# The fourth layer's expert network on tokens sorted by expert

### What does this kernel compute?

```python
def _L3_ffn_ref(hidden_states, gate_w, w_gate, w_up, w_down, sw_gate, sw_up, sw_down, shared_gate_w):
    x = hidden_states
    logits = jnp.einsum('bsh,eh->bse', x, gate_w)
    probs = jax.nn.softmax(logits, axis=-1)
    top_w, top_i = jax.lax.top_k(probs, K)
    top_w = top_w / jnp.sum(top_w, axis=-1, keepdims=True)
    onehot = jax.nn.one_hot(top_i, E, dtype=x.dtype)
    combine = jnp.einsum('bsk,bske->bse', top_w, onehot)
    g = jnp.einsum('bsh,ehi->besi', x, w_gate)
    u = jnp.einsum('bsh,ehi->besi', x, w_up)
    h = jax.nn.silu(g) * u
    expert_out = jnp.einsum('besi,eih->besh', h, w_down)
    moe_out = jnp.einsum('besh,bse->bsh', expert_out, combine)
    sh = jax.nn.silu(x @ sw_gate) * (x @ sw_up)
    shared_out = sh @ sw_down
    shared_gate = jax.nn.sigmoid(x @ shared_gate_w)
    return moe_out + shared_out * shared_gate
```

### What was edited?

The fourth layer calls a new stage, `stage_routed`. The shared expert keeps the old way (6 chunks of 128 inner columns, three split products each). For the eight experts, the 2,048 pairs of token and choice are counted per expert, each expert's pairs are placed in whole tiles of 128, and at most 23 tiles arise. A table made by 16 small matrix products gives the token and the destination of each slot. GpSimd gathers each tile's rows from a scratch in device memory, TensorE turns them, multiplies them in plain float32 by the weights of the tile's expert (chosen by a register that TensorE reads), turns the inner rows and multiplies by the weights down; GpSimd scatters the results to a second scratch, from which they are loaded back, weighed, added, turned and added to `xT`. All weights of the eight experts are loaded into one buffer. Four half-chunks of the shared expert run among the tiles, its products down behind them. Buffers of earlier stages are released sooner, and semaphores are cleared and freed between stages.

```diff
+    def stage_routed(l, name):
+        NCH = -(-L3_SH // P)
+        ET, JW = 2 * NT // P + NE - 1, 24
+        GU, DN = CH * 2 * EH, 2 * C
+        PER = GU + DN
+        RING = 4
+        EARLY_CH = 4
+        EXTRA = {3: (4, 0), 8: (4, 1), 13: (5, 0), 18: (5, 1)}
...
+            we = sb("we", [P, NE * PER])
...
+            eo = sb("eo", [P, RING, C])
...
+            ps_g = st.enter_context(nc.psum_tensor(name + "ps_g", [P, 2, HALF], F32))
+            ps_u = st.enter_context(nc.psum_tensor(name + "ps_u", [P, 2, HALF], F32))
+            ps_y = st.enter_context(nc.psum_tensor(name + "ps_y", [P, CH, 2, HALF], F32))
+            ps_x, ps_e, ps_h, ps_o = ps_y[:, 0, 0, :], ps_y[:, 0, 1, :], ps_y[:, 1, 0, :], ps_y[:, 1, 1, :]
...
+                def load_expert(e):
+                    sp.dma_start(we[:, e * PER:(e + 1) * PER], io[name + "_we"][e]).then_inc(ld_we, 16)
...
+                sp.dma_start(wgate[:, :, :], io[name + "_gate"]).then_inc(s["ld_gate"], 16)
+                sp.dma_start(rank[:, :, :], io["rank"]).then_inc(s["ld_gate"], 16)
+                load_gu(0)
+                load_gu(1)
+                sp.dma_start(plan[:, :], io["plan"]).then_inc(s["ld_plan"], 16)
+                load_gu(2)
+                load_gu(3)
+                for e in range(NE):
+                    load_expert(e)
+                load_dn(0)
+                load_dn(1)
+                load_gu(4)
+                load_gu(5)
+                load_dn(2)
+                load_dn(3)
+                for n in range(RING):
+                    sp.wait_ge(s[f"placed{n}"], 16 * len(range(n, ET, RING)))
+                for q in range(4):
+                    for k in range(2):
+                        first = k * NT + 2 * q * P
+                        sp.dma_start(rows[k][:, 2 * q:2 * q + 2, :],
+                                     chosen_dram[first:first + 2 * P, :].rearrange("(a p) d -> p a d", p=P)) \
+                            .then_inc(s[f"back{q}"], 16)
+                load_dn(4)
+                load_dn(5)
...
+            @block.gpsimd
+            def _(pool):
+                def gather(j):
+                    need(pool, s["xt_done"], j - RING + 1)
+                    pool.indirect_dma_start(out=xrows[:, j % RING, :], out_offset=None, in_=tok_dram,
+                                            in_offset=bass.IndirectOffsetOnAxis(ap=tokeni[:, j:j + 1], axis=0),
+                                            bounds_check=NT - 1, oob_is_err=False).then_inc(s[f"gathered{j % RING}"], 16)
+
+                def place(j):
+                    pool.wait_ge(s["eo_ready"], j + 1)
+                    pool.indirect_dma_start(out=chosen_dram, out_offset=bass.IndirectOffsetOnAxis(ap=sloti[:, j:j + 1], axis=0),
+                                            in_=eo[:, j % RING, :], in_offset=None,
+                                            bounds_check=2 * NT - 1, oob_is_err=False).then_inc(s[f"placed{j % RING}"], 16)
+
+                pool.memset(h[:, :, EH:C], 0.0).then_inc(s["cleared"], 1)
+                pool.wait_ge(s["tok_stored"], 16)
+                pool.wait_ge(s["tokeni_ready"], 1)
+                for j in range(RING):
+                    gather(j)
+                pool.wait_ge(s["sloti_ready"], 1)
+                for n in range(ET):
+                    if n + RING < ET:
+                        gather(n + RING)
+                    if n >= 2:
+                        place(n - 2)
+                place(ET - 2)
+                place(ET - 1)
...
+                def tile_high(j):
+                    act.wait_ge(s["xt_done"], j + 1)
+                    need(act, s["egu_done"], j - 1)
+                    act.activation(xt[:, j % 2, :], ps_x[:, 0:C], ACT.Identity).then_inc(s["xt_ready"], 1)
+
+                def tile_silu(j):
+                    act.wait_ge(s["egu_done"], j + 1)
+                    need(act, s["ht_done"], j - 1)
+                    act.activation(h[:, j % 2, 0:EH], ps_e[:, 0:EH], ACT.Silu).then_inc(s["esilu_done"], 1)
+
+                def inner_high(j):
+                    act.wait_ge(s["ht_done"], j + 1)
+                    need(act, s["eo_done"], j - 1)
+                    act.activation(ht[:, j % 2, :], ps_h[:, 0:C], ACT.Identity).then_inc(s["ht_ready"], 1)
...
+                tile_high(0)
+                tile_high(1)
+                act.wait_ge(s["cleared"], 1)
+                for n in range(ET + 1):
+                    if n < ET:
+                        tile_silu(n)
+                    if n + 2 < ET:
+                        tile_high(n + 2)
+                    if n >= 1:
+                        inner_high(n - 1)
+                    if n in EXTRA:
+                        silu(*EXTRA[n])
+                    if n == 20:
+                        dn_split(0)
+                    if n == 22:
+                        dn_split(1)
...
+                def tile_product(j):
+                    dve.wait_ge(s["esilu_done"], j + 1)
+                    x = h[:, j % 2, 0:EH]
+                    dve.tensor_tensor(x, x, ps_e[:, EH:2 * EH], ALU.mult).then_inc(s["eprod_ready"], 1)
+
+                def tile_out(j):
+                    dve.wait_ge(s["eo_done"], j + 1)
+                    need(dve, s[f"placed{j % RING}"], 16 * (j // RING))
+                    dve.tensor_copy(eo[:, j % RING, :], ps_o[:, 0:C]).then_inc(s["eo_ready"], 1)
...
+                route_dve(dve, lt, one, rank[:, :, :], 3)
+                dve.wait_ge(s["ld_plan"], 16)
+                choice = lt[:, 2:4, :, :].rearrange("p k t e -> p (k t) e")
+                by_choice = lambda x: x.rearrange("p (e i) -> p i e", e=NE)
+                of_choice = lambda v, n: v.unsqueeze(2).to_broadcast([P, 16, n])
+                for_choice = lambda v, n: v.unsqueeze(1).to_broadcast([P, 16, n])
+                dstep.link(dve.tensor_copy(by_choice(hot[:, :]), choice))
+                dve.tensor_tensor_scan(before[:, :], carry, hot[:, :], 0.0, ALU.mult, ALU.add).then_inc(s["before_ready"], 1)
...
+                dve.wait_ge(s["count_done"], 1)
+                total = ps_o[:, 16 * NE:17 * NE]
+                fits = reach[:, 0:NE, :]
+                dstep.link(dve.tensor_tensor(fits, total.unsqueeze(2).to_broadcast([P, NE, 8]),
+                                             steps128[:, 0:8].unsqueeze(1).to_broadcast([P, NE, 8]), ALU.is_gt))
+                dstep.link(dve.tensor_reduce(ends[:, 0, :], fits, AX_X, ALU.add))
...
+                dve.tensor_tensor(token[:, :, 0:JW], tile_of[:, :, :], of_choice(number_of, JW), ALU.mult)
+                dve.tensor_tensor(token[:, :, JW:2 * JW], tile_of[:, :, :], of_choice(choice_of, JW), ALU.mult)
+                dstep.wait()
+                for i in range(16):
+                    need(dve, s["table_done"], i - 7)
+                    dve.tensor_scalar(same[:, i % 8, :], offset, slot[:, 2, i:i + 1], None, ALU.is_equal).then_inc(s["same_ready"], 1)
+                    if i == 7:
+                        product(1, 0)
+                        gu_split(2)
+                        product(1, 1)
...
+                product(2, 0)
+                dve.wait_ge(s["table_done"], 16)
+                dstep.link(dve.tensor_copy(where[:, 0:2, :], ps_h[:, 0:2 * JW].rearrange("p (a j) -> p a j", a=2)))
+                number, spare = where[:, 0, :], where[:, 3, :]
+                dstep.link(dve.tensor_scalar(spare, number, 1.0, -1.0, ALU.max, ALU.add))
+                dve.tensor_copy(tokeni[:, :], spare).then_inc(s["tokeni_ready"], 1)
...
+                for n in range(ET + 2):
+                    if n < ET:
+                        tile_product(n)
+                    if n >= 2:
+                        tile_out(n - 2)
+                    if n in EXTRA:
+                        product(*EXTRA[n])
+                    if n in (1, 4, 6, 9, 11, 19):
+                        weigh((1, 4, 6, 9, 11, 19).index(n))
+                    if n == 21:
+                        dn_split(0)
+                    if n == 23:
+                        dn_split(1)
...
+                def turn_rows(j):
+                    pe.wait_ge(s[f"gathered{j % RING}"], 16 * (j // RING) + 16)
+                    need(pe, s["xt_ready"], j)
+                    for k in range(CH):
+                        ins = pe.transpose(ps_x[:, k * P:(k + 1) * P], xrows[:, j % RING, k * P:(k + 1) * P], ident[:, :])
+                    ins.then_inc(s["xt_done"], 1)
+
+                def expert_gate_up(j):
+                    pe.wait_ge(s["xt_ready"], j + 1)
+                    need(pe, s["eprod_ready"], j)
+                    for k in range(CH):
+                        c = slice(k * P, (k + 1) * P)
+                        ins = pe.matmul(ps_e[:, 0:2 * EH], xt[:, j % 2, c], we[:, ds(of_tile[j] * PER + k * 2 * EH, 2 * EH)],
+                                        start=(k == 0), stop=(k == CH - 1))
+                    ins.then_inc(s["egu_done"], 1)
+
+                def turn_inner(j):
```

(97 more changed lines are left out.)

263 lines of the change are left out of this document (added).

### What does the profiler show before the change?

The page is one execution under the profiler, slowest core; times in us unless marked ns, Lnnn a source line. Parts: engine busy times, 40 slices in busy tenths (PEclk is TensorE's granted clock), DMA queues, the critical chain, the costliest instruction groups (busy, mean ns, idle before and its releaser), DMA issues. The chain is left out here.

```text
span 1284.9 us, 17012 instructions
## 1 busy us (share of the span) xinstructions
PE 1202.6 (94%) x5972; PEld 845.4 (66%) x5972; DVE 924.0 (72%) x1822; ACT 661.0 (51%) x1514; POOL 520.9 (41%) x423
## 2 busy tenths in 40 slices
PE   7989999999989999999899997999999988599998
PEld 2455656565557767433468884999999963268877
DVE  7967677676767997972543434899999999963355
ACT  3267777767655545544344434544444447352344
POOL 1068676666612321630064331555555530415520
PEclk9999999999999999999889999999999999899999
DMA  2132221221011101400444523011111000011112
GB/s 99 29 83 59 50 58 52 57 50 29 23 43 33 46 21 49 156 1 1 174 134 150 182 93 119 17 34 38 39 41 34 13 1 33 1 52 56 42 29 66
DMA packets 31939, 73.42 MB, mean 57 GB/s; under 512 B 5442, under 2 KB 15171, under 8 KB 29296
## 3 DMA queue, kind: packets, MB, share of 16 engines
q1 hardware_dynamic: 29280, 67.44, 17.1%
q0 software_dynamic: 1536, 3.86, 1.0%
q10 hardware_dynamic: 1040, 1.05, 0.2%
HBM read 55.89 MB, written 6.29 MB: 48 GB/s over the span
## 5 line engine op out<-in xcount | busy, mean ns | idle before, releaser
L186 POOL TENSOR_TENSOR sums<-scans 128x512 f32<-128x512 f32 x56 | 75.5, 1348 | 302.2 <-DVE scans L169 198.5
L593 POOL TENSOR_TENSOR probs<-probs,stats 128x512 f32<-128x512 f32 x64 | 83.9, 1310 | 103.7 <-DVE stats L765 103.7
L655 ACT ACTIVATE probs<-ps_s,stats 128x256 f32<-128x256 f32 (+1 forms) x256 | 104.3, 426 | 28.4 <-DVE stats L759 28.2
L203 DVE RECIPROCAL sums<-sums 128x256 f32<-128x256 f32 x56 | 97.4, 1740 | 21.5 <-POOL sums L191 21.5
L759 DVE CUSTOM_DVE_ANT_0 ps_s<-ps_s,mask 128x256 f32<-128x256 f32 (+1 forms) x256 | 83.2, 385 | 23.4 <-PE ps_s L891 23.1
L191 POOL TENSOR_TENSOR sums<-sums,terms 128x512 f32<-128x512 f32 x56 | 76.0, 1357 | 4.4
L2135 PE MATMUL K_ps_kvp<-K_wqkv_hi,K_xin_hi 128*128 128x256 f32 x256 | 74.8, 292 | 0.0
L1085 POOL TENSOR_TENSOR L3hid<-L3hid,L3sig 128x1024 f32<-128x1024 f32 x17 | 46.1, 2717 | 68.1 <-DVE L3hid L1193 37.8
L867 PE MATMUL ps_p<-xin,wkvq 128*128 128x512 f32 x144 | 70.1, 610 | 3.7 <-ACT qraw L644 1.8
L662 ACT ACTIVATE probT<-ps_t 128x768 f32<-128x768 f32 x64 | 52.2, 816 | 39.2 <-PE ps_t L902 39.2
L2135 PE MATMUL K_ps_kvp<-K_wqkv_lo,K_xin_hi 128*128 128x256 f32 x256 | 72.3, 283 | 0.0
(11 more groups left out here) (422 smaller groups left out, 3535.3 us busy)
## 6 DMA issues: line engine op xcount, KB each, us to landing
E_fc<-l_fc_dram SPq DMA_DIRECT2D x16, 1024.0 KB, 7.3
qswap<-qraw SPq DMA_DIRECT2D x60, 128.0 KB, 2.3
ahead<-l_wqkv_dram SPq DMA_DIRECT2D x16, 384.0 KB, 3.3
L3wgu<-L_w_dram SPq DMA_DIRECT2D x17, 256.0 KB, 2.6
L0wgu<-L_w_dram SPq DMA_DIRECT2D x14, 256.0 KB, 2.6
L3wdn<-L_w_dram SPq DMA_DIRECT2D x17, 128.0 KB, 2.0
wkvq<-w_l0a_dram SPq DMA_DIRECT2D x4, 512.0 KB, 4.2
wo<-w_l0a_dram SPq DMA_DIRECT2D x4, 512.0 KB, 3.7
```

Source lines behind the costliest of these rows:

```text
L186: pstep.mark(pool.tensor_tensor(sums[:, k, :, :], scans[:, k, :, 0, :], scans[:, k, :, 1, :], ALU.add))
L203: dstep.mark(dve.reciprocal(den, den))
L593: pool.tensor_tensor(p1, p1, rs[:, 0:2].unsqueeze(2).to_broadcast([P, 2, T]), ALU.mult)
L655: ins = act.activation(dst[:, i % 2, :], src[:, i % 2, :], ACT.Exp, bias=stats[:, g % 4, 4 + i:5 + i], scale=-1.0, accum_out=stats[:, g % ...
```

### What were the times without the change?

| what | value |
| --- | --- |
| median time of three runs | 1283.92 us |
| span of the profiled execution | 1284.9 us |
| TensorE busy over the span | 1202.6 us (94%) |
| VectorE, ScalarE, GpSimd busy | 924.0, 661.0, 520.9 us |
| 1200 to 1250 us: TensorE busy, products | 50.00 us, 211 |
| the same stretch: VectorE, ScalarE, GpSimd busy | 22.64, 18.68, 18.63 us |
| a VectorE step of the routing on 128x64 numbers | 0.22 us |

### Did it help?

Faster: a run takes 0.76% less time than it did.

The changed kernel took 1275.49 us, the median of four runs (1274.21 to 1276.19), against 1284.24 us of the kernel before beside it (four runs, 1282.8 to 1286.05). The ratio is 0.9924, 95% interval 0.991 to 0.9939: faster by about 8.8 us. The span of the profiled execution is 1274.3 us; in these runs the measured time is 1.8 us longer than the span (1276.13 us against 1274.3).

The account below looks back on a forecast made before the run. TensorE was taken to bound the kernel where the change acts, with 94 us of products removed. First tile at 1170, tiles 72 us to 1242, tail 24 us: predicted 1266 us, range 1246 to 1287.

Parts of the forecast that it names:

- What goes, 94 us, all on the path: Fourth layer's products: 11 of 17 chunks removed, 396 products at 0.237 us each, 94 us, all on the path.
- The first tile at 1170 us: Ahead of the tiles: sort, table and first gather, with shared-expert half-chunks and transposes beside them; first tile put at 1170.
- The experts' weights, some 35 us: Ahead of the first tile: all expert weights, about 5 MB, must be in; at 7.3 us per 1 MB load, some 35 us.
- The tiles at 2.8 us, bound by the round trip: Tiles pass TensorE, ScalarE, VectorE and back with single PSUM buffers: 2.8 us each, plus 8 us for half-chunks, 72 us.
- The tail, 24 us: After the tiles: scatter, reload and weighing, 16 us in the second layer; with last shared chunk, adds and store, 24 us.

### Why was the prediction right in direction and range, and half the gain was missed?

Main cause of the outcome: 94 us of split products left a stretch that TensorE bounds, and 87 us came back on the same path. In the traces the fourth layer's expert stage went from 155.7 to 148.7 us (147.5 in a second trace of the changed kernel), and the whole from 1284.24 to 1275.49 us. The largest part that came back is the tiles, 63.8 us beyond the shared expert's work that runs among them: 23 tiles at 2.49 us are 57.3 us, the rest is mostly a slow first tile (its products up took 2.71 us in place of 1.18, at a granted clock of 0.50) and 3.6 us in which TensorE stood idle, 0.9 us of them for gathers. The forecast was 1266 us, in a range of 1246 to 1287.

- **What goes, 94 us, all on the path.** This held. TensorE was busy for 145.50 of the last 149.86 us before. The forecast counted 396 split products; by the records it was 384, and four plain float32 products of 3.6 us together, 94.6 us in all.
- **The first tile at 1170 us.** It came at 1169.57, but by luck: the stage began 3.6 us earlier than in the trace of before, which is scatter (a kernel with the old stage and only the new buffers and semaphores took 1285.76 us against 1285.43). Counted from the stage's first load, 40.8 us were forecast and 44.0 measured. The term left out was the start: the products began 11.8 us after the first load where it had been 5.8. The new stage dropped two products of 512 columns ahead of its router, whose results nobody reads; TensorE, idle for 4.08 us, then ran the router at a granted clock of 0.56 in 6.33 us, and the clock was 0.50, the 1.2 GHz level, over the turning of the tokens behind it. With those unread products put back alone, the router took 3.74 us and the start 8.95 us. The other 3.1 us are that turning: the forecast let the transposes run beside the sort, but these 16 stand on TensorE ahead of its first product, for 3.65 us.
- **The experts' weights, some 35 us.** This was wrong by half and cost nothing. The 7.3 us for a 1 MB load were the time of one load, not a rate. With eight loads in flight, and the store of the tokens to their scratch beside them, the changed kernel moved 385 GB/s between 1138 and 1150 us, and the rate was down to 100 GB/s from 1150 on, 18 us after the first of them was issued. The gathers began only at 1160.46 us, when the table was ready. The Trainium skill, page "DMA: Bandwidth & Descriptors", section "Specifications", puts the ceiling of the fabric at 435 GB/s; the 385 GB/s at a full DMA share lie below it.
- **The tiles at 2.8 us, bound by the round trip.** The size came out near (75.2 us in all, 72 forecast), the reason did not, and two errors of the sum partly cancelled. The step is shorter than forecast, 2.49 us. The four half-chunks of the shared expert among the tiles were put at 8 us, but their 48 products are 11.4 us at the forecast's own 0.237 us. The forecast took eight records of 3.70 us together for eight plain float32 products and gave a tile's four products 1.1 us. But one plain float32 product is two records in the trace (92 for the 46 products up), so those were four products; a tile's four take 1.18 + 0.87 = 2.05 us, and with the four turns TensorE needs 2.49 us. TensorE's own work sets this step, not the round trip, and the register read shows nowhere on the chain. GpSimd stands close behind: its two transfers for each tile take 2.65 us for a pair, longer than TensorE's step, and it catches up while TensorE works on a half-chunk. With half of each tile's products left out, the tiles took 67.1 us in the trace, not the 51.5 that taking their time off would give: GpSimd's pairs ran back to back in long stretches then, and TensorE waited 7.6 us for gathers. The Trainium skill, page "FP8 and Floating Point Precision", section "TensorE Precision Notes", gives true float32 four passes through the array; two products of 352 columns at 2.4 GHz would then take an estimated 1.17 us, and the trace agrees with 1.18.
- **The tail, 24 us.** This is the step that failed most: 29.6 us. The forecast took the second layer's 16 us for scatter, reload and weighing and added the last chunk; it did not see that the weights down of the last two shared chunks are issued on the queue behind the reload of 2 MB of rows. The load that the chain passes through landed 6.31 us after its buffer came free, TensorE sat idle for 4.92 us, and its clock fell with that (0.55 over the twelve products behind the load), so that they took 5.13 us where 24 had taken 5.50. With these loads issued earlier, into a spent buffer, and nothing else changed, the tail took 24.1 us, the 24 of the forecast, and the last rows were turned 16.3 us after the last tile in place of 22.5. That edit took away both the wait for the buffer and the place behind the reload; which of them weighs more was not tested apart. The Trainium skill, page "DMA: Bandwidth & Descriptors", section "Queues, rings and completion order", says that each DMA engine consumes the descriptors of a ring in order; the trace agrees, with a median of 6.1 us to landing for these 128 KB loads against 2.0 us before.

The way up to the first tile, the tiles and the tail missed by 3.2, 3.2 and 5.6 us, 12 in all. The early start of the traced execution hid 3.6 of it (1266 + 12 - 3.6 = 1274.4, and its span is 1274.3 us); the measured gain was 8.8 us, where 17.9 were forecast. With the unread products put back and the last loads issued early, both in one kernel, the time was 1270.77 us, against 1275.87 of the changed kernel beside it.

### What carries over to other kernels?

When dense work is traded for sorted work, sum what comes back on the same engine: here 94 us went and 87 returned, and with that little left, small terms at the two ends of the stage decide. Count a product's records in the trace against the loops of the code before taking a price from them. When a stage is rewritten, look at what the old one did besides its work (the unread products: with them the router ran at a granted clock of 1.00, without them at 0.56) and at what each load stands behind in its queue.

### What was not expected of the hardware?

- TensorE busy by the records did not mean the full clock. With the two unread products put back ahead of the router, TensorE was busy for 6.86 of 7.00 us with the router's 9-column products and the turning of the tokens, and the granted clock over that stretch was still 0.79: 1.00 over the router, 0.52 over the turning. The 16 turns took 3.55 us, as against 3.65 us without the unread products; in the kernel before, 16 turns of the same shape among the long products took 1.9 us.
- The same program varies by several microseconds: the changed kernel with the unread products put back and the last loads issued early took 1266.62 to 1272.6 us in five runs, and stages that nothing ahead of them had changed began up to 3.6 us apart. A difference of 3 us was seen in the parts of the stage and not in the whole time.
- A transfer through GpSimd now and then takes twice as long: most of the 46 take GpSimd about 1.0 us, those at 1191.46 and 1207.37 us took 2.03 and 2.02, and TensorE then stood idle for 0.47 us until the gather issued at 1191.46 us had landed, at 1195.35 us.
